# Banded attention with a global key and three layernorms: shift steps in two quarters, weight centring in chunk 5, two powers in one GpSimd operation

## The diff under test

The five shift steps are split: the first three run in slot 3 of the second block of a pair, after the attention output is read, and the other two in slot 1 of the next block, after the feed-forward output is read; before, all five ran in slot 0 behind the maxima. centre_weights runs at the start of chunk 5 and not in the middle of chunk 7. The powers for the second layernorm of block n+1 and for the third of block n, which stood one behind the other in the same slot, are one operation on 128 x 2 numbers; the sums of the third lie in the other column for that, and the first and last blocks have it with one column.

```diff
+S_KEY0 = NG + 1
-S_RT3 = 20
@@ stage 1, VectorE, body(c)
+            if c == N1 - 3:
+                centre_weights()
             if not (last and par == 1):
                 norm(c + 1, 1 - par, use + par)
...
-                if last and par == 1 and w == 0:
-                    centre_weights()
@@ stage 2, VectorE
 def find_shifts(i, km):     # nshift, hilo, hilo
...
+        def shift_key0(i, km):
+
+            f, fp = i * RING + km // BF, km // BF % 2
             after(dve, "shift_step", 5 * f + 3)
             nc.vector.tensor_tensor(shift[:, :, :], hilo[:, fp, :, 0, :], hilo[:, fp, :, 1, :], ALU.add)\
                 .then_inc(s["shift_step"], 1)
             after(dve, "shift_step", 5 * f + 4)
             after(dve, "eg_done", f - 1)
-            nc.vector.tensor_tensor(earg[:, fp], shift[:, :, :], less, ALU.subtract).then_inc(s["shift_step"], 1)
+            nc.vector.tensor_tensor(earg[:, fp], shift[:, :, :], less(i, km), ALU.subtract).then_inc(s["shift_step"], 1)
@@ step
-                if g == 0 and (k - 1 + LEAD) % BF == BF - 1 and not (first and k == 0) and (k == 0 or ahead(k - 1, last)):
-                    find_shifts(i, k - 1 + LEAD)
@@ after the yff operation
+            if (k := at(slot, S_KEY0, first, last)) is not None and k % BF == BF - 1 and (k < 0 or ahead(k, last)):
+                shift_key0(i, k + LEAD)
@@ after the att operation
+            if main(slot):
+                k, g = main(slot)
+                if g == NG - 1 and (k + LEAD) % BF == BF - 1 and ahead(k, last):
+                    find_shifts(i, k + LEAD)
@@ yff, x1 and res
-                after(dve, ("rstd_done", 1), n + 1)
+                after(dve, "late_done", n + 1)
-                after(dve, ("rstd_done", 0), n + 1)
+                after(dve, "rstd_done", n + 1)
-                after(dve, ("rstd_done", 2), n + 1)
+                after(dve, "late_done", n + 2)
-                nc.vector.scalar_tensor_tensor(res[:, p, :], yff[:, p, 0:D], rs[:, 2, p:p + 1], x1[:, k % 4, :],
+                nc.vector.scalar_tensor_tensor(res[:, p, :], yff[:, p, 0:D], rs[:, 2, 1 - p:2 - p], x1[:, k % 4, :],
@@ GpSimd
+        def late_rstds(n, p, first, count):
+
+            if first == 0:
+                after(pool, "x1_squared", n + 1)
+            if first + count == 2 and n:
+                after(pool, "ff_squared", n)
+            rows = slice(1 + first, 1 + first + count)
+            nc.gpsimd.tensor_tensor(rs[:, rows, p], ss[:, rows, p], b["minus_half"][:, 0:count], ALU.pow)\
+                .then_inc(s["late_done"], 1)
@@ step
-            for which, offset in enumerate((S_RT1, S_RT2, S_RT3)):
-                if (k := at(slot, offset, first, last)) is not None:
-                    rstd(k, i, which)
+            if (k := at(slot, S_RT1, first, last)) is not None:
+                attention_rstd(k, i)
+            if (k := at(slot, S_RT2, first, last)) is not None:
+                late_rstds(base + k, k % 2, 0, 1 if first and k == 0 else 2)
+            if last and slot == S_RT2 + NG * (BODY + 1):
+                late_rstds(NT + 1, (BODY + 1) % 2, 1, 1)
```

More of the change, by code:

```diff
@@ L622, in stage2 @@
         "eps_set",
+        "rstd_done",
+        "late_done",
         "sums_done",
@@ L637, in stage2 @@
         "q0_scores", "v_all_in", "passed")}
-    for which in range(3):
-        s["rstd_done", which] = own.enter_context(nc.semaphore(f"rstd_done{which}"))
     v_in = [own.enter_context(nc.semaphore(f"v_in{i}")) for i in range(RING)]
@@ L939, in find_shifts @@
             after(dve, "a_read", NG * (i * BODY + km) + NG)
-            less = ngsc[:, bass.ds(i * BODY + km - 1, BF), :]
-            nc.vector.tensor_tensor(nshift[:, :, :], nmax[:, fp], less, ALU.min).then_inc(s["shift_step"], 1)
+            nc.vector.tensor_tensor(nshift[:, :, :], nmax[:, fp], less(i, km), ALU.min).then_inc(s["shift_step"], 1)
             after(dve, "shift_step", 5 * f + 1)
@@ L946, in find_shifts, with less @@
                 .then_inc(s["shift_step"], 1)
+        def less(i, km):
+            return ngsc[:, bass.ds(i * BODY + km - 1, BF), :]
+        def shift_key0(i, km):
+            f, fp = i * RING + km // BF, km // BF % 2
             after(dve, "shift_step", 5 * f + 3)
@@ L1050, in _ @@
                 find_shifts(0, m)
+                shift_key0(0, m)
             if m == 1:
@@ L1110, in step @@
                 after(act, "ff_read", base + k + 1)
-                square(yff[:, k % 2, :], squares[:, 1, k % 2, :], ss[:, 2, k % 2:k % 2 + 1]).then_inc(s["ff_squared"], 1)
+                square(yff[:, k % 2, :], squares[:, 1, k % 2, :], ss[:, 2, 1 - k % 2:2 - k % 2]).then_inc(s["ff_squared"], 1)
         load_frame(act, b, 2, 2, (1,))
@@ L1129, in _, with attention_rstd @@
     def _(pool):
-        def rstd(k, i, which):
+        def attention_rstd(k, i):
             n, p = i * BODY + k, k % 2
-            after(pool, ("att_squared", "x1_squared", "ff_squared")[which], n + 1)
-            nc.gpsimd.tensor_tensor(rs[:, which, p:p + 1], ss[:, which, p:p + 1], b["minus_half"][:, 0:1], ALU.pow)\
-                .then_inc(s["rstd_done", which], 1)
+            after(pool, "att_squared", n + 1)
+            nc.gpsimd.tensor_tensor(rs[:, 0, p:p + 1], ss[:, 0, p:p + 1], b["minus_half"][:, 0:1], ALU.pow)\
+                .then_inc(s["rstd_done"], 1)
+        def late_rstds(n, p, first, count):
[6 more added lines that the diff above has]
+                .then_inc(s["late_done"], 1)
         def key0_part(i, k):
```

## What the kernel has to compute

```python
# x: (1, 4096, 256) f32; 16 heads of 16; WINDOW = 64; row and column 0 are global
allowed = (abs(i - j) <= 64) | (i == 0) | (j == 0)
def attn(x):
    q, k, v = (heads(x @ W + b) for W, b in ((Wq, bq), (Wk, bk), (Wv, bv)))
    scores = where(allowed, einsum('bqhd,bkhd->bhqk', q, k) * 16 ** -0.5, -inf)
    return einsum('bhqk,bkhd->bqhd', softmax(scores), v).reshape(B, S, D) @ Wo + bo
def ffn(x):                       # FFT, complex matrix, inverse FFT: one real 256 x 256 matrix
    return real(ifft(fft(x) @ (w_freq_real + 1j * w_freq_imag))) + bias
x = x + layernorm(attn(layernorm(x)))
x = x + layernorm(ffn(layernorm(x)))
```

## Baseline

| what | value |
|---|---|
| time, median of 3 runs | 478.86 us (477.83 to 481.07) |
| profiled execution, and its span | 477.33 us, 475.6 us |
| TensorE, VectorE, ScalarE, GpSimd busy | 88%, 71%, 57%, 60% of the span |
| maxima (L925) | 120 operations, 953 ns each |
| powers of the blocks (L1133) | 99 operations, 609 ns each |
| five shift steps at 310.33 us | 0.35, 0.18, 0.19, 0.19, 0.19 us |
| centring, first reduction at 117.09 us, VectorE's next operation | 120.57 us |
| last chunk but one, part of q ready to part of k ready on ScalarE | 103.57 to 107.13 us |

### Profiler output for the unedited kernel

The page is one execution under the profiler, slowest core; times in us unless marked ns, Lnnn a source line. Parts: engine busy times, 40 slices in busy tenths (PEclk is TensorE's granted clock), DMA queues, the critical chain, the costliest instruction groups (busy, mean ns, idle before and its releaser), DMA issues.

```text
span 475.6 us, 14553 instructions
## 1 busy us (share of the span) xinstructions
PE 418.5 (88%) x5610; PEld 277.2 (58%) x5610; DVE 336.1 (71%) x666; ACT 273.3 (57%) x680; POOL 287.7 (60%) x426
## 2 busy tenths in 40 slices
PE   2889999799465697999899999999999999999994
PEld 1645555455232465666666666666666667677652
DVE  7687777575777457668778777778777787784453
ACT  1355555545000365677676766777767677688933
POOL 6024444253300356687777877778778778789944
PEclk9999999999675589999999999999999999999999
DMA  7617789999599719679598797897987976418201
GB/s 222 175 47 225 229 254 278 324 274 229 184 178 198 157 37 169 119 139 171 147 159 151 156 166 150 153 168 163 152 159 164 177 149 127 135 49 251 86 12 44
DMA packets 86088, 77.59 MB, mean 163 GB/s; under 512 B 8835, under 2 KB 82948, under 8 KB 86020
## 3 DMA queue, kind: packets, MB, share of 16 engines
q1 hardware_dynamic: 80164, 70.73, 66.8%
q10 hardware_dynamic: 5856, 5.94, 6.2%
HBM read 54.81 MB, written 21.57 MB: 161 GB/s over the span
## 4 chain that ended last, share of the span: by engine, by line
PE 52%; DVE 13%; issue 6%; ACT 1%; POOL 0%; POOLq 0%; DVEq 0%; ACTq 0%
PE psV L816 12%; PE psB L803 11%; DVE nmax L925 7%; PE psA L773 7%; PE psY L896 6%; PE psY L856 4%; PE psT L863 3%; PE psA L780 3%; PE psX L846 1%; DVE osum L989 1%; PE psX L907 1%; PE psX L871 1%; DVE nshift L941 1%; PE psA L880 1%; DVE rden L992 1%
## 5 line engine op out<-in xcount | busy, mean ns | idle before, releaser
L1087 ACT ACTIVATE prob<-psB 128x512 f32<-128x512 f32 x256 | 139.4, 598 | 63.3 <-PE psB L803 63.0
L925 DVE TENSOR_REDUCE nmax<-psA 128x4 f32<-128x768 f32 x120 | 114.4, 953 | 55.6 <-PE psA L780 55.5
L1160 POOL TENSOR_SCALAR_AFFINE_SELECT prob<-prob 128x512 f32<-128x512 f32 x128 | 81.5, 637 | 83.7 <-ACT prob L1087 83.1
L816 PE MATMUL psV<-prob,v_st 128*17 128x128 f32 x2048 | 83.5, 277 | 1.4 <-issue 1.4
L1164 POOL TENSOR_SCALAR_AFFINE_SELECT prob<-prob 128x512 f32<-128x512 f32 x128 | 84.7, 662 | 0.0
L803 PE MATMUL psB<-q_st,k_st 113*128 113x128 bf16 (+1 forms) x1024 | 81.7, 224 | 1.0 <-issue 1.0
L803 PEld LDWEIGHTS psB<-q_st,k_st 113*128 113x128 bf16 (+1 forms) x1024 | 59.1, 99 | 28.7 <-issue 24.5
L1133 POOL TENSOR_TENSOR rs<-ss,minus_half 128x1 f32<-128x1 f32 x99 | 59.1, 609 | 11.6 <-ACT squares L1071 11.6
L773 PE MATMUL psA<-k_st,q_st 49*64 49x192 bf16 x960 | 44.9, 262 | 21.7 <-DVE nmax L925 14.6
L432 POOL TENSOR_TENSOR part<-left,part 128x1024 bf16<-128x1024 f32 x16 | 34.1, 2128 | 48.7 <-DVE part L359 48.7
L816 PEld LDWEIGHTS psV<-prob,v_st 128*17 128x17 f32 x2048 | 46.5, 97 | 23.4 <-issue 19.8
(11 more groups left out here) (150 smaller groups left out, 665.2 us busy)
## 6 DMA issues: line engine op xcount, KB each, us to landing
k_st<-k_parts SPq DMA_DIRECT2D x26, 288.0 KB
v_st<-v_rows SPq DMA_DIRECT2D x16, 408.0 KB, 7.5
q_parts<-part SPq DMA_DIRECT2D x16, 384.0 KB, 3.8
k_parts<-part SPq DMA_DIRECT2D x8, 768.0 KB, 4.2
q_st<-q_parts SPq DMA_DIRECT2D x26, 192.0 KB
k_st<-k_parts SPq DMA_DIRECT2D x26, 192.0 KB
v_rows<-vrow SPq DMA_DIRECT2D x8, 544.0 KB, 6.1
xin<-in_L_attn_x SPq DMA_DIRECT2D x33, 128.0 KB, 6.3
```

The costliest lines, as they stand in the source:

```text
L816: op = nc.tensor.matmul(b["psV"][32 * hq:32 * hq + DV, g * P:g * P + P], v_st[:, r, j + t, 4 * g + hq, :], prob[:, g, hq, t, :], start=(t ...
L925: nc.vector.tensor_reduce(out=nmax[:, fp, j, :].rearrange("p (a h) -> p a h", a=2)[:, :, 2 * g:2 * g + 2], in_=psum[:, :, 0:2 * AW].rearra ...
L1087: nc.scalar.activation(prob[:, g, 2 * (u % 2):2 * (u % 2) + 2, :, :].rearrange("p h t n -> p (h t n)"), b["psB"][u % 2][:, :], ACT.Exp).th ...
L1160: nc.gpsimd.affine_select(out=prob[:, g, :, 0, :], in_=prob[:, g, :, 0, :], pattern=[[0, 4], [-1, P]], compare_op=ALU.is_ge, fill=0.0, bas ...
```

## Forecast, written ahead of the run

The prediction took TensorE to set the block loop's pace, waiting for VectorE's maxima. 478.9 - 10 (shift steps) - 2.4 (centring) is 466.5, put at 468 us because part may come back; range 463 to 474.

## On the chip

Change in run time: -3.2%.

The kernel with the change took 463.22 us (median of 4 runs, 462.06 to 467.21), the kernel before 479.25 us on the same chip. The ratio is 0.9684, 95% interval 0.9625 to 0.9743: faster by 12 to 18 us. The profiled execution of the kernel after was the slowest of its four, 467.21 us with a span of 465.5 us.

The account below looks back on a forecast made before the run.

Parts of the forecast that it names:

- main cause: In the block loop, moving the shift steps out of quarter 0 removes TensorE's waits for "on" and psA, about 10 us.
- The term that was too small: Block loop: TensorE's waits for "on" (0.23 us) and psA (0.52 us) go, 14 x 0.73, about 10 us.
- The 1.5 us that were added: Allowance on the sum of 466.5 us, since part of each wait may come back elsewhere, giving 468 us.
- just fit: Quarter 3 of the block before: three shift steps, 0.8 us, fit into VectorE's 0.89 us idle before the maxima.
- The centring: First stage: leaving the last chunk gives back about 2.4 us; in the 4.16 us wait for x it costs nothing.
- The merged power: GpSimd saves some 0.5 us a block, but TensorE hardly waits for it there; 0 to 1 us.
- The strongest way to the other side: Block loop: full quarter 3 delays quarter 0's maxima, yff waits for two inputs; 16 pairs lose 0.5 us, 485 us; slower 0.04.

## Looking back

### Why the prediction was right

The prediction was 468 us with a range of 463 to 474; the kernel took 463.22 us, in the range at its lower end. The direction and the main cause hold; two terms were off.

**Main cause: the five shift steps stood in front of the next maxima, and TensorE had slack for only part of that time.** The prediction said that moving them out of quarter 0 removes TensorE's waits in 14 pairs of blocks: for "on", the normalised attention output that closes VectorE's division chain, and for psA, which TensorE may write again only when VectorE has taken its maxima. With the shift steps alone moved, the kernel took 467.11 us against 479.18, a ratio of 0.9687 (0.9596 to 0.9779); the whole change has 0.9684 (0.9625 to 0.9743). So the shift steps are by far the largest part; intervals of this width leave room for the two or three microseconds of the rest. No wait for "on" or for the maxima is left in the steady pairs, and a pair of blocks takes 17.65 us where it took 18.69.

The four kernels with steps left in quarter 0 lie on one line; the two without lie off it. The distance is from the start of the maxima of quarter 0 to that of quarter 1, in a block with a shift; the period is that of a pair of blocks:

| kernel | distance | period of a pair | period - distance |
|---|---|---|---|
| five steps behind the division chain | 3.65 us | 18.75 us | 15.10 |
| before | 3.59 us | 18.69 us | 15.10 |
| powers merged, steps as before | 3.55 us | 18.65 us | 15.10 |
| two of the five steps moved to quarter 1 | 3.01 us | 18.10 us | 15.09 |
| all five steps out of quarter 0, nothing else | 2.43 us | 17.65 us | 15.22 |
| the whole change | 2.43 us | 17.65 us | 15.22 |

As long as VectorE is late, each hundredth of that distance is a hundredth of the period. With the steps gone VectorE waits 0.38 us for TensorE before the maxima, and the floor is TensorE's: the line meets 17.65 us at 2.55 us, so of the 1.16 us by which the distance fell 1.04 counted. VectorE's own work in the quarter fell by more, 1.62 us: the division chain opens 0.87 us behind the maxima (339.61 to 340.48) and not 2.03 (309.46 to 311.49), and "on" takes 0.46 us less. TensorE had about 0.6 us of that in hand (an estimate, 1.62 - 1.04). With all five steps in quarter 3 the distance was 2.45 us and the period still 18.68 us: there the delay stands between quarter 3 and quarter 0.

**The term that was too small: 0.73 us a pair, measured 1.04.** It stands for the idle times in front of two TensorE instructions, 0.23 and 0.52 us, which add up to 0.75. Waiting costs more than the idle time shown: the transposition of "on" took 0.44 us behind its wait and takes 0.39 us without, and from the scores before it to the psA matmuls behind it TensorE took 1.82 us (312.33 to 314.15) and now takes 0.78 us (342.48 to 343.26). The difference of two steady periods, or of these distances, has the whole cost; the sum of visible idle times had about 70% of it. 14 x 1.04 is 14.6 us, not 10. The 1.5 us that were added because part of each wait might come back went the wrong way as well, so the time lies within 0.3 us of the range's lower end; with the measured terms (14.6, 2.0 and 0.6 us) the sum would have been 461.7 us.

**What the account of that cost left out: VectorE and GpSimd get in each other's way.** The prediction took the steps, from 310.33 to about 311.5, as the delay. In fact they also pushed "on" onto a masking operation of GpSimd, where it took 0.88 us and not 0.42. That this is no matter of the steps' own length was seen twice. With the five steps put behind the division chain, still in quarter 0, "on" took 0.43 us, but the steps shift and earg took 0.50 and 0.55 us in place of 0.19, and the time did not change measurably (ratio 1.0004, 0.9963 to 1.0045). With all five in quarter 3 they took 2.19 us for a nominal 1.2, and of the 14.6 us only a few were left (ratio 0.9927, 0.9881 to 0.9973). The forecast that three steps "just fit" into 0.89 us of idle time held, partly by luck: it priced them at 0.8 us, but nshift met a GpSimd operation there and took 0.56 us, and the three took 1.00 us (338.64 to 339.64), beginning and ending in overlap with their neighbours. Nothing is left of the gap, and the maxima of quarter 0 still follow those of quarter 3 after 2.18 us (337.43 to 339.61), as they did before (307.28 to 309.46). Five do not fit. The other two run in quarter 1 at 0.18 and 0.19 us. The Trainium skill, "GPSIMD Engine Reference", section 1 (Specifications), says that GpSimd shares its SBUF interfaces with VectorE, with contention for VectorE instructions in a 2-port perf mode or with two SBUF inputs. The rows agree in part: nshift, shift, earg, "on" and the subtraction of the first stage read two SBUF tensors and are stretched when they start during a masking operation or another large GpSimd operation, while osum, which reads one of its two from PSUM, takes 0.42 to 0.44 us in all the traces. The conversion of nshift to bf16, with one SBUF input, was stretched as well when it started during a masking operation (0.54 to 0.61 us in place of 0.18, five times); whether it runs in such a mode no trace shows. And GpSimd's powers, though they read SBUF, stretched none of these: steps that started during a power kept their 0.18 and 0.19 us, "on" its 0.42 us.

**The centring: 2.4 us forecast, 2.0 us in its own trace.** The centring does fit into the wait for x in chunk 5 (1.27 us of that wait are left). With the centring alone moved the second stage opened at 124.86 us and not at 126.87, and the kernel took 476.50 us against 479.18 (ratio 0.9931, 0.9888 to 0.9973), 1.3 to 5.4 us less. The forecast missed that the second subtraction of the last chunk, now earlier, starts during GpSimd's subtraction and takes 1.81 us and not 1.22. In the profiled execution of the whole change nothing of it is seen, because TensorE was granted its lower clock (0.50 of full speed) from 93 to 96 us, and chunk 7 came 2.00 us later; kernels without the new centring had that too (0.89 and 0.77 over 84 to 99 us, as against 1.00). The two traces with the new centring also show TensorE waiting for the first shift rows at the opening of the second stage (4.83 and 3.17 us for the DMA), the others 0 to 0.31 us. In the eight traces the first shift step of the block loop starts anywhere between 173.6 and 177.5 us, so a gain of 2 us can't be followed into it in single traces. Whether the wait gives it back in every run, and why the wait is there, was not tried; the timed runs of the centring alone are faster in spite of it.

**The merged power: 0 to 1 us forecast, 0.6 us by the period.** Merging the powers alone gave a ratio of 0.9961 (0.9919 to 1.0004), no difference that the runs make sure of. Two powers in one GpSimd operation take 0.70 us, two operations 1.06 us: 0.36 us saved on GpSimd and not 0.5, but nobody on TensorE's path waits for GpSimd in that quarter.

**The strongest way to the other side**, late maxima in quarter 0 because quarter 3 is full (485 us), did not come about with three steps. With all five in quarter 3 the maxima did come 1.13 us late, and most of the gain was gone, but the kernel was still no slower than before (478.12 us against 479.69).

### What to carry to other kernels

Where two engines hand one buffer back and forth, measure a delay by the period of the loop, with and without it, and not by the idle times that the profile prints in front of single instructions. Before small VectorE steps are put into an idle gap, look at what GpSimd does in that gap: in this kernel one with two SBUF inputs that started during a masking operation lasted until that was over, so 0.19 us became 0.55 us; during a power it did not. A stretched operation that is moved out of the way may only hand the collision to its neighbour; what counts is the distance between the two instructions that the other engine waits for.

### What the runs showed of the hardware that was not expected

- A VectorE operation with two SBUF inputs that started during a masking operation of GpSimd ended shortly after it: shift of 128 x 32 numbers 0.56 us in place of 0.19, ended 0.04 us after the masking operation; "on" 0.88 us in place of 0.42, ended 0.27 us after it. During a power it was not stretched: "on" took 0.42 us from 341.24, during the power from 340.75 to 341.45. The other way round GpSimd gives way: a masking operation that started during "on" took 0.82 us in place of 0.64, and a pair of powers, the second of which started during "on", took 1.31 us in place of 1.06.
- A power on GpSimd took 0.55 us for one number per partition and 0.70 us for two: the second number cost 0.15 us.
- Gaps of 0.3 to 2.2 us in TensorE's instruction stream, with nothing that the profile shows as their cause, fall into other pairs in every execution; periods have to be compared in pairs without one.
